# Cross-attention and quantised SwiGLU on 8 cores: rows of two tiles turned by DMA, two rows loaded repeated, spare products, an earlier verdict and new orders

## The diff under test

- The gate and up rows of tiles 2 and 3 are no longer turned by PE. After rounding, a pass ("q_made") takes the offset off and writes the row as bf16 into the space of the turned x, and a transposing DMA on SyncE's queue writes it turned to where PE reads it. The passes gate:2, gate:3 and up:2 are on ACT, up:3 on POOL. The second half of w_down is issued behind three of these four DMAs.
- The rows inv_inter and s_down are loaded into all 128 partitions (from DRAM, repeated) instead of into 4 and spread by DVE.
- Four times four spare products of 128x128 stand in PE's table: before the first turning of x, before the first scores, and twice after the last scores.
- The verdict: one check is early, all six are on ACT, and sum, flag and verdict stand before the last scaling and last sum of the output.
- The tables of the loads and of all four engines have a new order, and some steps change the engine.

```diff
--- before.py
+++ after.py
@@ -20,7 +20,9 @@
 SCALE_MIN = 1e-8
 LIMIT = 10.0
 WARM_UP = 12
+SPARE = 4
 LAID_OUT = 4
+TURNED_BY_DMA = {"gate": (2, 3), "up": (2, 3), "inter": ()}
 QUADRANT = 32
 
 
@@ -32,49 +34,50 @@
 
 
 LOADS = """
-x0_half:0 x0_half:1 x:1 ctx_t:0 smooth_rows:0 other_rows:0 x:2 ctx:0 ctx_t:1 ctx_t:2 x:3 ctx:1 ctx:2 w_gate:0
-ctx_t:3 w_gate:1 ctx:3 w_up:0 w_up:1 w_down:0 w_down:1
+x0_half:0 x0_half:1 ctx_t:0 smooth_rows:0 x:1 x:2 ctx:0 ctx_t:1 other_rows:0 x:3 ctx:1 ctx_t:2 ctx:2 w_gate:0
+inv_inter:0 ctx_t:3 ctx:3 w_up:0 w_gate:1 w_up:1 w_down:0 s_down:0 turn_gate:2 turn_up:2 turn_gate:3 w_down:1
+turn_up:3
 """
 LAST_HALVES = (0, 1)
 ADDED_BY_DMA = ()
 DVE_ORDER = """
...
-scale_gate:2 inverse_gate:2 most_up:2 up_made:0 inverse_up:2 inter_made:0 inter_clipped:0 gate_made:1
-most_gate:3 scale_gate:3 inverse_gate:3 most_inter:0 up_made:1 most_up:3 inverse_inter:0 gate_made:2
-inverse_up:3 rounded_up:3 up_made:2 inter_made:2 inter_clipped:2 most_inter:1 scale_inter:1 inverse_inter:1
-gate_made:3 most_inter:2 scale_inter:2 inverse_inter:2 up_made:3 inter_made:3 inter_clipped:3 down_scaled0:0
-down_scaled1:0 most_inter:3 down_scaled0:1 inverse_inter:3 down_scaled1:1 down_scaled0:2 res_added1:1
-down_scaled1:2 down_scaled0:3 res_added1:2 down_scaled1:3 res_added1:3 checked:3 checks_summed:0 judged:0
...
+y_made1:0 x_t_kept0:2 x_stats1:3 x_mean:3 exp_inv:1 y_var:0 spread_s_up:0 y_made1:1 row_max:2 exp_bias:2
+y_made0:1 y_mean:1 x_t_kept0:3 exp_inv:2 most_gate:0 scale_gate:0 y_made1:2 y_made0:2 inverse_gate:0 y_mean:2
+most_up:0 scale_up:0 row_max:3 inverse_up:0 smoothed_gate:1 most_gate:1 scale_gate:1 y_var:2 inverse_gate:1
+q_kept_gate:0 most_up:1 exp_inv:3 scale_up:1 y_made0:3 inverse_up:1 y_made1:3 y_mean:3 spread_s_gate:0
+most_gate:2 y_var:3 scale_gate:2 inverse_gate:2 most_up:2 gate_made:0 scale_up:2 inverse_up:2 up_made:0
+rounded_up:2 most_gate:3 scale_gate:3 inverse_gate:3 gate_made:1 smoothed_inter:0 most_inter:0 up_made:1
+inverse_inter:0 most_up:3 scale_up:3 inverse_up:3 gate_made:2 up_made:2 smoothed_inter:1 q_kept_inter:0
+most_inter:1 scale_inter:1 inverse_inter:1 gate_made:3 down_scaled1:0 down_scaled0:0 res_added1:0 most_inter:2
+scale_inter:2 inverse_inter:2 up_made:3 inter_made:3 inter_clipped:3 down_scaled1:1 down_scaled0:1 most_inter:3
+scale_inter:3 inverse_inter:3 down_scaled1:2 down_scaled0:2 q_kept_inter:3 res_added1:2 checks_summed:0
+down_scaled0:3 judged:0 down_scaled1:3 res_added1:3
 """
 ACT_ORDER = """
...
-x_t_kept1:3 rounded_gate:0 y_squared:2 exp_made:3 probs_t_kept:3 q_kept_gate:0 q_kept_up:0 rounded_gate:1
-silu_loaded:0 y_squared:3 q_kept_gate:1 silu_made:0 rounded_gate:2 q_kept_up:1 rounded_up:2 q_kept_gate:2
-silu_made:1 rounded_gate:3 q_kept_up:2 q_kept_gate:3 silu_made:2 q_kept_inter:0 q_kept_up:3 checked:0
-silu_made:3 rounded_inter:2 q_kept_inter:1 checked:1 q_kept_inter:2 rounded_inter:3 q_kept_inter:3 checked:2
-checked:4 checked:5
+x_t_kept0:0 x_t_kept1:0 exp_made:0 probs_t_kept:0 x_t_kept0:1 x_t_kept1:1 x_centred:2 exp_made:1 probs_t_kept:1
+x_t_kept1:2 y_squared:0 x_centred:3 exp_made:2 probs_t_kept:2 y_squared:1 x_t_kept1:3 checked:0 rounded_gate:0
+y_squared:2 exp_made:3 rounded_up:0 probs_t_kept:3 silu_loaded:0 rounded_gate:1 q_kept_up:0 rounded_up:1
+y_squared:3 q_kept_gate:1 rounded_gate:2 q_made_gate:2 silu_made:0 q_kept_up:1 q_made_up:2 rounded_gate:3
+q_made_gate:3 silu_made:1 rounded_up:3 silu_made:2 checked:1 checked:2 silu_made:3 q_kept_inter:1 checked:3
+q_kept_inter:2 checked:4 rounded_inter:3 checked:5
 """
 POOL_ORDER = """
-x_rstd:0 x_rstd:1 x_rstd:2 y_rstd:0 y_normed:0 smoothed_up:0 smoothed_gate:0 x_rstd:3 rounded_up:0 scale_gate:0
-y_var:1 y_rstd:1 y_normed:1 smoothed_gate:1 y_rstd:2 y_normed:2 smoothed_gate:2 smoothed_up:2 rounded_up:1
-y_var:3 y_rstd:3 y_normed:3 scale_up:2 smoothed_gate:3 smoothed_inter:0 smoothed_up:3 scale_inter:0 inter_made:1
-scale_up:3 rounded_inter:0 inter_clipped:1 smoothed_inter:1 smoothed_inter:2 rounded_inter:1 smoothed_inter:3
-res_added0:0 scale_inter:3 res_added1:0 res_added0:1 res_added0:2 res_added0:3
+x_rstd:0 x_rstd:1 y_mean:0 x_rstd:2 y_rstd:0 y_normed:0 smoothed_gate:0 smoothed_up:0 y_var:1 y_rstd:1
+y_normed:1 x_rstd:3 exp_bias:3 smoothed_up:1 y_rstd:2 y_normed:2 smoothed_gate:2 smoothed_up:2 y_rstd:3
+y_normed:3 smoothed_gate:3 inter_made:0 inter_clipped:0 smoothed_up:3 scale_inter:0 rounded_inter:0 inter_made:1
+inter_clipped:1 q_made_up:3 inter_made:2 rounded_inter:1 inter_clipped:2 smoothed_inter:2 res_added0:0
+rounded_inter:2 smoothed_inter:3 res_added0:1 res_added1:1 res_added0:2 res_added0:3
 """
 PE_ORDER = """
-x_turned0:0 x_turned1:0 scored:0 x_turned1:1 x_turned0:1 probs_turned:0 attended0:0 attended1:0 scored:1
-x_turned0:2 x_turned1:2 probs_turned:1 attended0:1 scored:2 attended1:1 x_turned0:3 probs_turned:2 x_turned1:3
-attended0:2 attended1:2 scored:3 q_turned_up:0 q_turned_gate:0 probs_turned:3 attended0:3 attended1:3
-projected_gate:0 q_turned_gate:1 projected_up:0 q_turned_up:1 projected_gate:1 q_turned_gate:2 projected_up:1
-q_turned_up:2 projected_gate:2 q_turned_gate:3 projected_up:2 q_turned_inter:0 q_turned_up:3 projected_gate:3
-projected_up:3 lowered0:0 q_turned_inter:1 lowered1:0 q_turned_inter:2 lowered0:1 lowered1:1 lowered0:2
-q_turned_inter:3 lowered1:2 lowered0:3 lowered1:3 flag_summed:0
+warm:0 x_turned0:0 x_turned1:0 warm:1 scored:0 probs_turned:0 x_turned0:1 x_turned1:1 attended0:0 scored:1
+attended1:0 x_turned1:2 probs_turned:1 x_turned0:2 attended1:1 scored:2 attended0:1 x_turned0:3 probs_turned:2
+x_turned1:3 attended1:2 attended0:2 scored:3 warm:2 warm:3 probs_turned:3 q_turned_gate:0 q_turned_up:0
+attended0:3 attended1:3 q_turned_gate:1 projected_gate:0 projected_up:0 q_turned_up:1 projected_gate:1
+projected_up:1 projected_gate:2 projected_up:2 q_turned_inter:0 projected_gate:3 lowered1:0 lowered0:0
+q_turned_inter:1 projected_up:3 lowered1:1 q_turned_inter:2 lowered0:1 lowered1:2 lowered0:2 q_turned_inter:3
+lowered0:3 flag_summed:0 lowered1:3
 """
 
 
...
 
 
 def build(nc, x, ctx, ctx_t, w, smooth_rows, other_rows, out):
@@ -107,6 +110,7 @@
     CHECKS = 3 * WCOLS // CHECK
     SPLIT = 2048
     SMOOTH_ROWS = {"inv_gate": (0, D), "inv_up": (D, 2 * D)}
+    REPEATED = ("inv_inter", "s_down")
     ROWS = SMOOTH_ROWS | {"s_gate": (0, I), "s_up": (I, 2 * I), "inv_inter": (2 * I, 3 * I), "s_down": (3 * I, 3 * I + D)}
 
     with ExitStack() as stack:
@@ -159,6 +163,7 @@
         probs = sb("probs", [P, TILES, KEYS])
         probs_t = sb("probs_t", [P, TILES, P])
         yb = sb("yb", [P, TILES, D], BF16)
+        whole = xnt[:].rearrange("p t c q -> p t (c q)").bitcast(BF16).rearrange("p t (w d) -> p t w d", w=2)
         q_t = [sb("q_gate_t", [P, TILES, DC, P], BF16), sb("q_up_t", [P, TILES, DC, P], BF16)]
         gate = sb("gate", [P, TILES, I])
         inter = sb("inter", [P, TILES, I])
@@ -196,6 +201,7 @@
         ct_in = [sem(f"ct_in{t}") for t in range(LAID_OUT)]
         w_in = [[sem(f"w_{n}_in{c}") for c in range(2)] for n in ("gate", "up", "down")]
         rows_in = {"smooth": sem("smooth_rows_in"), "other": sem("other_rows_in")}
+        row_in = {k: sem(f"row_{k}_in") for k in REPEATED}
         rows_cleared = {"smooth": sem("smooth_rows_cleared"), "other": sem("other_rows_cleared")}
         warm_made, consts_made, ident_made = sem("warm_made"), sem("consts_made"), sem("ident_made")
         checked = {"act": sem("w_checked_act"), "dve": sem("w_checked_dve")}
@@ -203,6 +209,7 @@
         w_split = sem("w_split")
         stored = [sem(f"stored{t}") for t in range(TILES)]
         y_stored = [sem(f"y_stored{t}") for t in range(TILES)]
+        turned_in = {(w, t): sem(f"q_{w}_in{t}") for w in TURNED_BY_DMA for t in TURNED_BY_DMA[w]}
         res_again, stored_again = sem("res_again"), sem("stored_again")
 
 
@@ -299,6 +306,14 @@
             eng.tensor_scalar(rows, rows, q_inv[:, t, which:which + 1], ROUND,
                               ALU.mult, ALU.add).then_inc(signal("rounded_" + NAMES[which], n), 1)
 
+        def make_whole(eng, n, which):
+
+            t = n % TILES
+            eng.wait_ge(*made("scored", n))
+            eng.wait_ge(*made("rounded_" + NAMES[which], n))
+            eng.tensor_scalar(whole[:, t, which, :], quantised(which, t), -ROUND, None,
+                              ALU.add).then_inc(signal("q_made_" + NAMES[which], n), 1)
+
         def multiply(eng, n):
 
             t = n % TILES
@@ -316,7 +331,7 @@
         def smooth_inter(eng, n):
             t = n % TILES
             if first_here("smoothed_inter", n):
-                eng.wait_ge(*made("spread_inv_inter", 0))
+                eng.wait_ge(row_in["inv_inter"], 16)
             eng.wait_ge(*made("inter_clipped", n))
             eng.tensor_tensor(inter[:, t, :], inter_b[:, t, :], inv_i,
                               ALU.mult).then_inc(signal("smoothed_inter", n), 1)
@@ -343,6 +358,8 @@
                 "rounded_gate": lambda n: round_rows(eng, n, GATE),
```

(73 more changed lines are left out.)

## The computation

```python
def dynamic_quant(x, inv_smooth):
    xs = x.astype(float32) * inv_smooth
    scale = maximum(max(abs(xs), axis=-1, keepdims=True) / 127, 1e-8)
    return clip(round(xs / scale), -127, 127), scale

def quant_gemm(q, x_scale, w_q, w_scale):
    return (q @ w_q.T) * x_scale * w_scale[None, :]

# x, ctx: (32, 128, 1024); w_gate, w_up: (512, 1024); w_down: (1024, 512)
a = layernorm(x) @ ctx.T                      # scores, per batch
x = x + softmax(a) @ ctx
h = layernorm(x).astype(bfloat16)
qg, sg = dynamic_quant(h, inv_gate)
qu, su = dynamic_quant(h, inv_up)
inter = silu(quant_gemm(qg, sg, w_gate, s_wgate)) * quant_gemm(qu, su, w_up, s_wup)
inter = clip(inter, -10, 10).astype(bfloat16)
qi, si = dynamic_quant(inter, inv_inter)
out = x + quant_gemm(qi, si, w_down, s_wdown)
```

## Baseline

| | |
|---|---|
| median of 3 runs | 80.83 us (80.79 to 81.18) |
| profiled execution, its own time | 81.64 us |
| its span, slowest core | 79.8 us (cores 77.1 to 79.8) |
| busy PE, DVE, ACT, POOL | 62.1, 60.4, 48.0, 48.2 us |
| HBM read, written | 12.66, 2.10 MB |

### Its profile

The page is one execution under the profiler, slowest core; times in us unless marked ns, Lnnn a source line. Parts: engine busy times, 40 slices in busy tenths (PEclk is TensorE's granted clock), DMA queues, the critical chain, the costliest instruction groups (busy, mean ns, idle before and its releaser), DMA issues.

```text
span 79.8 us, 1067 instructions; the slowest of 8 cores (77.1 to 79.8 us)
## 1 busy us (share of the span) xinstructions
PE 62.1 (78%) x318; PEld 38.3 (48%) x318; DVE 60.4 (76%) x127; ACT 48.0 (60%) x68; POOL 48.2 (60%) x56
## 2 busy tenths in 40 slices
PE   4998059979949979966999999969999999940000
PEld 4996059937828643953353555333643534300000
DVE  3960544597997899989999579998898998998100
ACT  6135250265665089657999963496796776999000
POOL 6822040004089997999999994999771499980000
PEclk9999955579988888888888888888888888888755
DMA  1998999999999999999983000000000000769200
GB/s 22 270 152 248 288 260 371 343 306 349 343 277 345 291 316 355 349 316 357 328 283 168 21 8 0 0 0 4 0 0 0 0 0 6 314 263 373 95 12 0
DMA packets 3479, 14.84 MB, mean 186 GB/s; under 512 B 392, under 2 KB 392, under 8 KB 2696
## 3 DMA queue, kind: packets, MB, share of 16 engines
q1 hardware_dynamic: 3472, 14.76, 57.2%
HBM read 12.66 MB, written 2.10 MB: 185 GB/s over the span
## 4 chain that ended last, share of the span: by engine, by line
PE 32%; POOL 18%; DVE 13%; ACT 11%; DMA 11%; issue 6%; SPq 2%; DVEq 0%; ACTq 0%; POOLq 0%
DMA contexts<-ctx_t 11%; POOL contexts L281 8%; ACT junk_act L539 8%; PE score_ps L758 7%; PE wide_ps L828 7%; POOL yb L273 4%; PE wide_ps L771 4%; POOL y_rstd L455 3%; DVE inter_b L307 3%; PE up_ps L813 3%; PE turn_ps L746 3%; PE score_ps L813 3%; PE gate_ps L813 3%; DVE most L611 2%; PE turn_ps L784 2%
## 5 line engine op out<-in xcount | busy, mean ns | idle before, releaser
L281 POOL TENSOR_TENSOR contexts<-yb,smooth_all 128x1024 f32<-128x1024 bf16 x7 | 14.9, 2147 | 0.3
L758 PE MATMUL score_ps<-contexts,xnt 128*128 128x128 f32 x64 | 10.3, 330 | 3.1 <-DMA contexts<-ctx_t 3.1
L758 PEld LDWEIGHTS score_ps<-contexts,xnt 128*128 128x128 f32 x64 | 10.0, 242 | 5.1 <-DMA contexts<-ctx_t 3.3
L771 PE MATMUL wide_ps<-contexts,probs_t 128*128 128x512 f32 x16 | 9.2, 694 | 1.4 <-ACT probs_t L500 1.4
L611 DVE TENSOR_REDUCE most<-contexts 128x1 f32<-128x1024 f32 x8 | 9.7, 1208 | 0.7 <-POOL contexts L281 0.7
L539 ACT ACTIVATE junk_act<-w_f 128x2048 bf16<-128x2048 uint16 x5 | 9.5, 1906 | 0.2
L828 PE MATMUL wide_ps<-w_f,qi_t 128*128 128x512 bf16 x32 | 9.3, 434 | 0.1
L813 PE MATMUL gate_ps<-w_f,q_gate_t 128*128 128x512 bf16 x32 | 9.1, 434 | 0.2 <-DVE gate L633 0.2
L481 ACT ACTIVATE ys<-xs,x_mv 128x1024 f32<-128x1024 f32 x4 | 4.6, 1148 | 6.3 <-DVE x_mv L578 6.2
L445 POOL TENSOR_TENSOR x_var<-x_mv,eps 128x1 f32<-128x1 f32 x4 | 0.8, 190 | 12.2 <-DVE x_mv L578 12.2
L572 DVE BATCH_NORM_STATS2 x_st<-xs 128x6 f32<-128x512 f32 x8 | 5.2, 673 | 3.7 <-DMA xs<-x 3.7
(11 more groups left out here) (81 smaller groups left out, 125.4 us busy)
## 6 DMA issues: line engine op xcount, KB each, us to landing
contexts<-ctx_t SPq DMA_DIRECT2D x4, 512.0 KB, 10.2
contexts<-ctx SPq DMA_DIRECT2D x4, 512.0 KB, 14.0
w_f<-w_gate SPq DMA_DIRECT2D x2, 1024.0 KB, 18.9
w_f<-w_up SPq DMA_DIRECT2D x2, 1024.0 KB, 25.1
w_f<-w_down SPq DMA_DIRECT2D x2, 1024.0 KB, 28.6
xs<-x SPq DMA_DIRECT2D x3, 512.0 KB, 8.2
out<-xs SPq DMA_DIRECT2D x3, 512.0 KB, 2.7
xs<-x SPq DMA_DIRECT2D x2, 256.0 KB, 2.8
```

Of the source, the lines that this page charges most:

```text
L281: eng.tensor_tensor(smooth[which][:, t, :], yb[:, t, :], inv[which], ALU.mult).then_inc(signal("smoothed_" + NAMES[which], n), 1)
L758: last = pe.matmul(scores, xnt[:, t, c, :], cts[:, t, c, :], start=(c == 0), stop=(c == DC - 1))
L771: pe.matmul(wide_ps[h][:], probs_t[:, t, :], cs[:, t, half(h)], start=True, stop=True).then_inc(signal(f"attended{h}", n), 1)
```

## Timing with the edit

New time over old: 1.0395, so slower.

The changed kernel took 83.93 us (83.74 to 84.91, 4 runs) where the one before took 81.0 us on the same chip: ratio 1.0395, 95% interval 1.029 to 1.050, so it is slower. Timed once more on another chip it was at 1.0274 (1.022 to 1.033). The profiled execution took 84.08 us, its span on the slowest core was 82.2 us (78.0 to 82.2). Disturbed runs are left out of all ratios, so a ratio need not be that of the two medians, and where too few undisturbed ones are left none is given.

What follows compares the result with a forecast made beforehand. Bounds in turn: loads at the start, waits between GpSimd, VectorE, ScalarE and the transposed products in the middle, the weights' verdict at the end. 80.8 - 2.3 - 1.0 - 0.5 + 0.9 = 77.9 us, range 76.0 to 80.6.

Steps and rivals of the forecast that it cites:

- The step on the verdict: At the kernel's end: the verdict's sum stands before the output's last scaling instead of following the output, saving about 2.3 us.
- The step on the first context: At the start: the first context load is issued ahead of one 512 KB load, some 2 us, counted as 1.0 us saved.
- the spare products: On TensorE: the spare products may keep the clock up, giving up to 1.6 us more, outside the sum.
- The step on TensorE's turnings: In the middle: four turnings of eight blocks leave TensorE; one of them lies on the chain, saving about 0.5 us.
- The step on GpSimd's extra work: On GpSimd: a net pass or so is added, 1.2 us a pass, partly in idle time, counted as 0.9 us lost.
- The way to slower that I named: Four DMA turnings queue behind one another; last up row and last half of w_down come late: 83 us; slower 0.14.

## Afterwards

### Why the prediction was wrong

I predicted 77.9 us (76.0 to 80.6) and 0.80 for faster; the kernel took 83.93 us against 81.0 us, ratio 1.040 (1.029 to 1.050).

**The main cause** is the turning by DMA of the last up row, with a second cause hidden behind it. The two kernels are level up to the scaling of tile 3's gate product (58.5 us before, 58.2 us after, medians of the cores). Behind it the way to the last sum grew from 13.2 us to 17.6 us, and that is the loss. Two things make most of it. The last up row goes by DMA: a pass of GpSimd over it (3.27 us on every core), then 3.3 us from SyncE's issue to the product that waits for it; before, TensorE turned the row in 0.7 us and ScalarE copied it in 1.0 us. The same queue makes the second half of the down weights (w_down) late, and TensorE waits 0.61 to 2.44 us for it on every core, just ahead of that product. Two further kernels, with the last context loaded first and some small steps moved in both, differ in the turning alone: with TensorE's it took 82.13 us, with the DMA's, behind a cheaper form of the pass (1.51 us), 84.76 us.

The second cause is on ScalarE, which makes two of the weight checks, 2 us each, ahead of work that tile 3 and the down products wait for; as long as the DMA route is slow, that is hidden. With the row turned by TensorE alone the last up product was scaled 2.7 us sooner, but the whole stretch shrank only to 17.1 us and the ratio stayed at 1.027. With one check moved into an idle place as well, and the last context loaded ahead of a repeated row, the stretch was 14.8 us and the ratio to the kernel before 0.981 (0.974 to 0.988). That run undid three things at once; the context's place alone gave 1.3 us at the last sum and nothing in this stretch. So 2.8 us of the 4.4 us came back. The other 1.6 us stay in the new orders, where both down products of tile 0 now stand ahead of the last up product; this was not undone, so its cause is not shown.

**The step on the verdict was right and too small.** I took 2.3 us off for the sum of the checks no longer following the output. From the last sum to the end it took 7.4 us and takes 4.2 us, 3.2 us less. But I counted the verdict's new place as free. It is free only while the checks are done in time: with two checks left behind the rounding of the last inter row, the verdict held TensorE's last product for 2.1 us, and the kernel with the DMA turning ran at 1.041. And the earlier checks had to go somewhere on ScalarE, where two of them blocked the copy of an inter row for 2.35 us once the DMA route was gone. This term needed a second, negative one.

**The step on the first context, and the spare products.** They were right where they acted and worth nothing at the end. I counted 1.0 us for the load, and up to 1.6 us more for the spare products. The first scores began at 8.44 us instead of 10.93 us on core 3, at full clock, 2.02 us instead of 3.78 us long. On all eight cores they now took 2.02 to 2.04 us, where seven of eight took 3.45 to 3.79 us before; no run left the spare products out, so it is not shown whether they did that. By tile 3 the gain was gone on core 3: 31.82 us against 31.93 us. The repeated rows, for which I had no term, are why: 256 KB of inv_inter ahead of the last context, with the DMA rate at 181 and 148 GB/s in those slices, and four cores waiting 2.2 to 4.0 us for it. With that load moved back no core waited more than 0.83 us. Even where the scores of tile 3 began sooner, nothing was left at the scaling of the first gate product: it comes at 44.0 us in the median of the cores, 41.6 us before. The slowest core, which is the metric, was 1.9 us above the median of the cores, 0.9 us before; the late context is not the reason, since with that load moved back it was 2.3 us.

**The step on TensorE's turnings is the one that failed.** I wrote that one turning of four lay on the chain and gave 0.5 us, and put nothing against it for the DMA that takes its place. TensorE did lose work (busy 58.7 us after 62.1 us, part of it because its clock was higher), but it was not what ended last there, so the freed time became waits: the holes in its row from slice 22 on. What replaced the turning costs more than it: from the scaling of tile 3's gate product to the scaling of its up product it is 7.1 us by DMA, 5.5 us with the cheaper form of the pass, 4.34 us by TensorE in the same orders, 1.86 us in the kernel before. In place of the gain of 0.5 us stands a loss, 2.6 us in the two kernels that differ in the turning alone.

**The step on GpSimd's extra work had the wrong size.** I counted 0.9 us, at 1.2 us a pass; but the row that I took this from is a step of 128x512, and the pass covers 128x1024. The one pass that mattered took 3.27 us, and it alone cost 1.6 us of the stretch: a second operation in the same instruction made it 1.51 us and the stretch 16.0 us.

**The way to slower that I named** gave 83 us with a chance of 0.14 in all; the kernel took 83.93 us. Its place was right and its mechanism only in part. The turnings landed 3.1 to 3.7 us after their issue on core 3, not 6 us, and did not queue behind one another for long. The row was late since it was started late, at 61.84 us, behind the rounding that ended at 58.4 us and the pass. The half of w_down queued between them was late too, as I had written: it landed 5.5 to 7.7 us after its issue, and TensorE waited for it on all eight cores, 0.61 us on core 3 and 2.2 and 2.4 us on two others, where the row itself was then in time. No run moved this load alone, so its share of the loss is not known. The price that I had no row for was the pass, not the transfer. I should have followed the last up row step by step through the new tables (rounding on ScalarE, pass on GpSimd, issue, landing) and compared that sum with the two steps of TensorE and ScalarE that it replaced: at least 2.7 us for the landing of a transfer alone, against 1.7 us for both in the trace of the kernel before.

The Trainium skill, "Advanced Engine Details and Errata", section "X-Bar Transpose (TRN2)", says that transposing DMAs are as fast as regular ones. The trace agrees as to a single small transfer, on core 3: 3.1 us to the landing of 256 KB turned, 2.8 us for a plain 256 KB load. Speed of the transfer was not what mattered here.

**What stays open.** The scaling of the first gate product comes 2.4 us later than before in the median, and the next three scalings of gate products win that back. VectorE's new order puts it behind the maximum of tile 2's up row; that was not tried. Two small steps of tile 3's exponential (exp_bias:3 and x_rstd:3), which I had blamed for it, gained nothing when moved back (ratio 1.027 with and without). Open are also the share of the late second half of w_down, the spare products, and the 1.6 us that stay in the new orders.

### What to carry to other kernels

A step that moves to a slower route is priced by its whole latency at the last tile, where nothing is left to hide it, and not by the work that the busy engine loses. Engines that work through fixed orders hide one cause behind another: if undoing a suspect moves its own stretch but not the end, look at which wait took its place, and undo both, before calling the suspect harmless. Filler work (checks, spare work) belongs in a place where the trace shows the engine idle, and a step that waits for its result not ahead of the last product. A load that stands in a queue behind transfers of computed rows waits with them: on core 3 the second half of w_down was issued at 54.75 us, the first at 17.27 us.

### What the runs showed of the hardware

- GpSimd took 3.27 us for a pass over 128x1024 with one operation (f32 in, bf16 out), on all eight cores, and 1.51 us when a second operation (times 1.0) was added. Its two-operation pass with f32 out took 1.12 us in the kernel before. ScalarE took 1.06 us for the pass that takes the offset off (f32 in, bf16 out).
- With a load of 256 KB that repeats one 2 KB row into 128 partitions ahead of the last context, the DMA rate of core 3 fell to 181 and 148 GB/s in two slices of 2.06 us, where the slices around have 333 and 370 GB/s. It fell in the same way, to 88 to 217 GB/s in two slices, on cores 1, 4 and 6, which with core 3 are the four that waited 2.2 us and more for the context. Their neighbours 0, 2, 5 and 7 had 274 to 415 GB/s in slices 11 and 12 with the same load, so the load alone does not make the fall. With it moved behind w_up, core 6 had 330 and 362 GB/s there, and a fall to 173 GB/s at slice 18.
- VectorE and GpSimd hold each other up: exp_bias:3 (128x1) on GpSimd took 1.16 us beside a 1.21 us smoothing of VectorE, and 0.19 us without one; smoothed_inter on VectorE took 2.54 us beside GpSimd's smoothing and 0.69 us without. In the kernel before inter_made on VectorE took 2.55 us and 0.69 us in the same two cases. The Trainium skill, "SBUF — State Buffer", section "Terms", says of the shared port pair that the loser fully blocks; these numbers agree.
- On core 3 TensorE's granted clock had a mean of 0.95, 0.80 in the profiled execution of the kernel before, and a product of 512 columns took 388 ns instead of 434 ns. The change did not bring this: later executions of the kernel before had 0.89 to 0.97 on every core, and one of the changed kernel with two small steps moved had 0.79 to 0.82 on four cores. It gained little at the end, since TensorE was not what ended last: core 5 of the kernel before, at 0.955, needed 17.1 us from the scaling of its first gate product to that of its last, its slower neighbours 16.95 us, and 12.9 us from there to the last sum, they 13.2 us.
